# Casting ten of 32 weight chunks per expert to bf16 in DRAM during attention

**Profile.** The page is one execution under the profiler, slowest core; times in us unless marked ns, Lnnn a source line. Parts: engine busy times, 40 slices in busy tenths (PEclk is TensorE's granted clock), DMA queues, the critical chain, the costliest instruction groups (busy, mean ns, idle before and its releaser), DMA issues.

```text
span 2096.2 us, 29581 instructions; the slowest of 8 cores (2036.2 to 2096.2 us)
## 1 busy us (share of the span) xinstructions
PE 1702.8 (81%) x10195; PEld 892.3 (43%) x10195; DVE 631.3 (30%) x1368; ACT 553.5 (26%) x985; POOL 756.9 (36%) x771
## 2 busy tenths in 40 slices
PE   5888788898861018999999999999999999999710
PEld 2444344443431014545646645545445445455300
DVE  2434546455544321222221222231122222221122
ACT  0455443443510003302303203203114023032035
POOL 3011000000003255345656656655556555455100
PEclk9999999999875558999999999999999999999955
DMA  9666223131230047567988978989889889889256
GB/s 166 108 108 105 59 66 89 52 83 52 71 96 17 0 91 132 96 102 136 159 133 146 152 130 144 145 147 139 135 144 159 133 138 169 123 134 159 30 150 200
DMA packets 118431, 241.10 MB, mean 115 GB/s; under 512 B 49434, under 2 KB 58906, under 8 KB 117346
## 3 DMA queue, kind: packets, MB, share of 16 engines
q0 software_dynamic: 97632, 195.11, 57.0%
q1 hardware_dynamic: 20658, 44.10, 7.2%
HBM read 622.98 MB, written 43.59 MB: 318 GB/s over the span
## 4 chain that ended last, share of the span: by engine, by line
PE 71%; DMA 8%; DVE 7%; issue 6%; ACT 4%; another core or an unknown queue 2%; SPq 1%; DVEq 0%; ACTq 0%; POOL 0%; POOLq 0%
PE pb L745 28%; PE pb L770 27%; PE m L983 3%; DMA out<-yb 3%; PE m L994 3%; PE m L1089 2%; DMA x1s<-yb,toku 2%; PE o L1153 1%; DMA GR<-gates_d 1%; PE m L1017 1%; DMA lrb_s<-lrb 1%; PE m L1005 1%; PE pb L722 1%; DVE bloc L1353 1%
## 5 line engine op out<-in xcount | busy, mean ns | idle before, releaser
L745 PE MATMUL pb<-xT,ring 128*128 128x512 bf16 (+3 forms) x4096 | 586.9, 304 | 28.6 <-ACT hT L785 21.9
L770 PE MATMUL pb<-ring,hT 128*128 128x512 bf16 x2624 | 569.0, 379 | 5.3 <-issue 4.1
L785 ACT ACTIVATE hT<-pb,b1t 128x512 bf16<-128x512 f32 (+3 forms) x512 | 254.9, 532 | 865.6 <-PE pb L745 802.6
L745 PEld LDWEIGHTS pb<-xT,ring 128*128 128x128 bf16 x4096 | 348.5, 98 | 262.3 <-issue 42.2
L652 POOL DMA_INDIRECT ring<-w,widx x256 | 252.6, 987 | 398.2 <-PE pb L745 146.2
L770 PEld LDWEIGHTS pb<-ring,hT 128*128 128x128 bf16 x2624 | 256.1, 98 | 314.9 <-issue 8.7
L835 DVE COPY ring<-ring 128x2048 bf16<-128x2048 bf16 x256 | 179.8, 721 | 475.9 <-DMA ring<-w,widx 446.1
L661 POOL DMA_INDIRECT ring<-w,widx x256 | 264.6, 1034 | 87.6 <-issue 66.8
L1628 POOL DMA_DIRECT2D x1b<-x1t x16 | 8.5, 533 | 413.4 <-DVE x1t L1364 413.4
L1516 ACT ACTIVATE P<-sc 128x1024 bf16<-128x1024 f32 x96 | 97.6, 1017 | 118.8 <-PE sc L1136 118.6
L815 DVE TENSOR_SCALAR yb<-pb,ment 128x512 f32<-128x512 f32 x82 | 60.7, 750 | 185.1 <-PE pb L770 178.2
(11 more groups left out here) (186 smaller groups left out, 1267.3 us busy)
## 6 DMA issues: line engine op xcount, KB each, us to landing
x_in<-x_comb POOLq DMA_DIRECT2D x42, 256.0 KB, 6.0
x1t<-x_comb SPq DMA_DIRECT2D x16, 512.0 KB, 3.4
x1s<-x1t SPq DMA_DIRECT2D x16, 512.0 KB, 2.7
ring<-w,widx POOLq DMA_INDIRECT x512
yb<-x1s SPq DMA_DIRECT2D x16, 512.0 KB, 4.3
out<-yb SPq DMA_DIRECT2D x16, 512.0 KB, 4.9
xTc<-gates_d SPq DMA_DIRECT2D x16, 256.0 KB, 4.8
GR<-gates_d SPq DMA_DIRECT2D x16, 256.0 KB, 6.3
```

The costliest lines, as they stand in the source:

```text
L745: ins = e.matmul(PB[bk][:, 0:n], ring[s][:, j * 2048 + kc * 256 + fi * 128: j * 2048 + kc * 256 + fi * 128 + 128], xt[:, kc * 768 + col:kc ...
L770: ins = e.matmul(PB[bk][:, :], hT[:, ft * 768 + b * 128:ft * 768 + (b + 1) * 128], ring[b // XS[g]][:, j * 2048 + f4 * 512:j * 2048 + (f4 ...
L785: e.activation(hT[:, ft * 768 + col:ft * 768 + col + n], PB[2 + 2 * s + ft % 2][:, 0:n], AF.Gelu, bias=b1t[g % 2][:, s * 32 + ft:s * 32 + ...
```

**Old kernel.**

- median of 3 runs: 2076.08 us
- profiled execution: 2097.8 us, span 2096.2 us (core 1, the slowest; the others 2036.2 to 2088.4)
- PE busy: 1702.8 us (81%)
- DVE / ACT / POOL busy: 631.3 / 553.5 / 756.9 us
- GpSimd's DMA queue: 195.11 MB, 57.0% of 16 engines' span
- SyncE's DMA queue: 44.10 MB, 7.2%
- HBM read, written: 622.98 MB, 43.59 MB
- stages, about: attention to 645 us, lists and tables to 738, experts to 1990, last layernorm to the end

**Task.**

```python
# x: [4, 4096, 1024] float32
x = layernorm(x + attention(x))      # local window of 256, 64 pooled latents, gates, output projection
x = layernorm(x + experts(x))
# experts: 8 experts, top 2 of each token, weights normalised
h = gelu(einsum('bsd,edh->bseh', x, w1) + b1)          # hidden size 4096
expert_out = einsum('bseh,ehd->bsed', h, w2) + b2
out = (top_p[..., None] * take(expert_out, top_i)).sum(axis=2)
```

**Patch.** The first ten chunks of each of the 8 experts (80 of 256, all of them w1) are cast from float32 to bf16 by DRAM-to-DRAM DMAs on GpSimd's queue, four in each of the attention steps 12 to 31. The expert stage fetches these chunks from the bf16 copy, with index tables of their own (`wlow`), and waits for all 80 casts before its first weights. GpSimd's stores of `x1b` for tiles 0 to 11, and the loads of x tiles 40 and 41, are now issued inside this loop over the steps, which waits for the exponentials of the step before.

```diff
@@ -36,6 +36,9 @@
 TB = NT // NB
 C_IE, C_EB, C_J16, C_FR, C_P, C_TOK = 0, 8, 16, 32, 40, 41
 NCST = 57
+
+NCAST = 10
+CAST0 = 12
 
 NS = 32
 NX = 6
@@ -180,6 +183,8 @@
     out_ap = nc.dram_tensor("out", [2048, D], F32, kind="ExternalOutput").ap()
     x1s = nc.dram_tensor("x1s", [NTOK, D], F32).ap()
     x1b = nc.dram_tensor("x1b", [NTOK, D], BF16).ap()
+    w_low = nc.dram_tensor("w_low", [NE, NCAST, 128, 2048], BF16).ap()
+    w_low_rows = w_low.rearrange("e c p n -> (e c p) n")
     lists = nc.dram_tensor("lists", [NLIST, 2], F32).ap()
     gates_d = nc.dram_tensor("gates_d", [4, 32, 512], BF16).ap()
 
@@ -278,6 +283,7 @@
         rowi = alloc(es_ffn, "rowi", [128, 2 * NT], U32)
         bidx = alloc(es_ffn, "bidx", [128, 41], U32)
         widx = alloc(es_ffn, "widx", [128, 16], U32)
+        wlow = alloc(es_ffn, "wlow", [128, 16], U32)
         b1idx = alloc(es_ffn, "b1idx", [128, 16], U32)
         ment = alloc(es_ffn, "ment", [128, 82], F32)
         toku = alloc(es_ffn, "toku", [128, 41], U32)
@@ -288,7 +294,7 @@
         yb = [alloc(es_ffn, f"yb{i}", [128, D], F32) for i in range(6)]
         b1t = [alloc(es_ffn, f"b1t{i}", [128, 64], F32) for i in range(2)]
         b2_sb = alloc(es_ffn, "b2_sb", [8, D], BF16)
-        tb = alloc(es_ffn, "tb", [128, 288], F32)
+        tb = alloc(es_ffn, "tb", [128, 304], F32)
         tbig = alloc(es_ffn, "tbig", [128, 384], F32)
         fst = tb
         es_ffn.close()
@@ -320,6 +326,7 @@
         d_own = [sem(f"d_own{i}") for i in range(RD)]
         d_for = [sem(f"d_for{i}") for i in range(RD)]
         d_add = sem("d_add")
+        d_cast = sem("d_cast")
         d_b2 = sem("d_b2")
         d_z = [sem(f"d_z{i}") for i in range(5)]
         d_out = [sem(f"d_out{i}") for i in range(5)]
@@ -528,7 +535,7 @@
             def W(a, k):
                 return tb[:, a:a + k]
             T_n, T_q, T_mx, T_rp, T_fa, T_t, T_R = 0, 8, 16, 24, 32, 40, 48
-            T_bb, T_es, T_us, T_rb, T_wx, T_fo = 192, 208, 224, 240, 256, 272
+            T_bb, T_es, T_us, T_rb, T_wx, T_fo, T_wl = 192, 208, 224, 240, 256, 272, 288
             e.tensor_copy(W(T_n, 8), bank[:, TB * 8:TB * 8 + 8]).then_inc(v_tb, 1)
             nxt()
             big816 = tbig[:, 0:128].rearrange("p (a b) -> p a b", b=16)
@@ -582,9 +589,17 @@
             e.scalar_tensor_tensor(W(T_rb, 8), W(T_wx + 8, 8), -60000.0, W(T_fo, 8), ALU.add, ALU.mult).then_inc(v_tb, 1)
             nxt()
             e.tensor_scalar(widx[:, 8:16], W(T_rb, 8), 60000.0, None, ALU.add).then_inc(v_wx, 1)
+            e.tensor_scalar(W(T_wl, 16), W(T_es, 16), 128.0 * NCAST, cst[:, C_P:C_P + 1],
+                            ALU.mult, ALU.add).then_inc(v_tb, 1)
+            nxt()
+            e.tensor_copy(wlow[:, 0:8], W(T_wl, 8)).then_inc(v_wx, 1)
+            e.wait_ge(v_wx, 3)
+            e.scalar_tensor_tensor(W(T_rb, 8), W(T_wl + 8, 8), -60000.0, W(T_fo, 8), ALU.add, ALU.mult).then_inc(v_tb, 1)
+            nxt()
+            e.tensor_scalar(wlow[:, 8:16], W(T_rb, 8), 60000.0, None, ALU.add).then_inc(v_wx, 1)
             e.tensor_scalar(W(T_bb, 16), W(T_bb, 16), 128.0, -float(PADROW), ALU.mult, ALU.add).then_inc(v_tb, 1)
             nxt()
-            e.wait_ge(v_wx, 2)
+            e.wait_ge(v_wx, 4)
             e.scalar_tensor_tensor(W(T_rb, 16), W(T_es, 16), float(LSTR), W(T_bb, 16), ALU.mult, ALU.add).then_inc(v_tb, 1)
             nxt()
             e.tensor_tensor(W(T_rb, 16), W(T_rb, 16), W(T_us, 16), ALU.mult).then_inc(v_tb, 1)
@@ -649,20 +664,22 @@
             g, c, j = i // 32, i % 32, i % RD
             if i >= RD:
                 chunk_done(e, i - RD)
+            src, idx = (w_low_rows, wlow) if c < NCAST else (w_rows, widx)
             e.indirect_dma_start(
-                out=ring[0][:, j * 2048:(j + 1) * 2048], out_offset=None, in_=w_rows,
-                in_offset=bass.IndirectOffsetOnAxis(ap=widx[:, g:g + 1], axis=0),
+                out=ring[0][:, j * 2048:(j + 1) * 2048], out_offset=None, in_=src,
+                in_offset=bass.IndirectOffsetOnAxis(ap=idx[:, g:g + 1], axis=0),
                 element_offset=c * 128 * 2048).then_inc(d_own[j], 16)
 
-        def second_weights(e, i, last_row):
+        def second_weights(e, i, last_row, last_low):
 
             g, c, j = i // 32, i % 32, i % RD
             e.wait_ge(v_cp, i + 1)
+            src, idx, last = (w_low_rows, wlow, last_low) if c < NCAST else (w_rows, widx, last_row)
             e.indirect_dma_start(
-                out=ring[1][:, j * 2048:(j + 1) * 2048], out_offset=None, in_=w_rows,
-                in_offset=bass.IndirectOffsetOnAxis(ap=widx[:, 8 + g:9 + g], axis=0),
+                out=ring[1][:, j * 2048:(j + 1) * 2048], out_offset=None, in_=src,
+                in_offset=bass.IndirectOffsetOnAxis(ap=idx[:, 8 + g:9 + g], axis=0),
                 element_offset=c * 128 * 2048,
-                bounds_check=last_row, oob_is_err=False).then_inc(d_for[j], 16)
+                bounds_check=last, oob_is_err=False).then_inc(d_for[j], 16)
 
         def scatter_add(e, g, b):
             k = BO[g] + b
@@ -675,13 +692,15 @@
 
         def experts_gpsimd(e):
             last_row = e.to_reg(7 * 4096 + 127)
+            last_low = e.to_reg(7 * 128 * NCAST + 127)
             for b in range(NB_EARLY, NB):
                 route_gpsimd(e, b)
             for r in range(2):
                 e.wait_ge(d_sc[r], 16 * NT)
             e.wait_ge(v_bx, 16)
             meta_gather(e, 0)
-            e.wait_ge(v_wx, 3)
+            e.wait_ge(v_wx, 5)
+            e.wait_ge(d_cast, 16 * NE * NCAST)
             for i in range(3):
                 first_weights(e, i)
             for b in range(NBG[0]):
@@ -694,7 +713,7 @@
             for i in range(NCH):
                 if i + LA < NCH:
                     first_weights(e, i + LA)
-                second_weights(e, i, last_row)
+                second_weights(e, i, last_row, last_low)
                 g, c = i // 32, i % 32
                 if g and 10 <= c < 10 + 2 * NBG[g - 1] and c % 2 == 0:
                     scatter_add(e, g - 1, (c - 10) // 2)
@@ -1620,12 +1639,26 @@
             e.dma_start(x1b[2048:NTOK, :], zero_in).then_inc(d_padb, 16)
             emptied(e, ("gk",))
             e.dma_start(wo_t[:, :], wo_in).then_inc(d_wo, 16)
-            for t in range(NT):
-                if t == 4:
+            def x1b_store(t):
+                e.wait_ge(v_x1, t + 1)
+                e.dma_start(x1b[t * 128:(t + 1) * 128, :], x1t[t % 2][:, :]).then_inc(d_x1b[t % 2], 16)
+
+            def cast(n):
+                ex, c = divmod(n, NCAST)
+                e.dma_start(w_low[ex, c, :, :], w_in[ex, c, :, :]).then_inc(d_cast, 16)
+
+            for s in range(CAST0, NS):
+                e.wait_ge(s_ex, 3 * s)
+                if s == 19:
                     x_load(40)
                     x_load(41)
-                e.wait_ge(v_x1, t + 1)
-                e.dma_start(x1b[t * 128:(t + 1) * 128, :], x1t[t % 2][:, :]).then_inc(d_x1b[t % 2], 16)
+                t = out_tile_at(s - 1)
+                if t is not None:
+                    x1b_store(t)
+                for n in range(4 * (s - CAST0), 4 * (s - CAST0 + 1)):
+                    cast(n)
+            for t in range(12, NT):
+                x1b_store(t)
 
             e.wait_ge(v_lg, NT)
             for q in range(2):
```

**Outcome.** Change in run time: +9.1%.

The kernel became slower: 1.0913 times the time before (95% interval 1.0732 to 1.1095). The ratio leaves out runs in which one die was slowed, which happens to the kernel before as well; the plain median of 2339.74 us holds such runs.

A forecast was written before the change was run, and what follows sets the result against it. TensorE was taken to bound the kernel where the weights are used. Terms 4 + 10 + 7 + 8 - 8 gave +21 us, taken as +14 because contention may overlap slack: 2090 us, range 2062 to 2135.

The forecast's parts named there:

- That the experts gain next to nothing: Expert stage: TensorE, busy 1036.53 of 1060 us, bounds it; halving the read of ten chunks in 32 frees an unneeded queue.
- 8 us saved at the start of the experts: Start of the experts, tokens and first chunks on one queue: five half-size chunks shorten gaps of 14.28 and 8.58 us.
- 4 us for the tables: Index tables: a few more dependent VectorE steps at about 1.4 us each, +4 us.
- The size of a cast: Attention: a cast priced like a load, 3.2 us of all DMA engines; four per 19 us step add 0.68 to 0.25.
- 7 us for the gate loads under contention: Attention: gate loads take longer while sharing the DMA engines with the casts, +7 us.
- 10 us in the tail: Tail: x1b stores (3.67 us) and x reloads (3.15 us) on the chain, stores behind the last casts, +10 us.
- 8 us for two x tiles loaded later: Step 19's two x tiles load only after step 18's exponentials, behind its casts, +8 us.
- a backlog of casts that outlives attention: End of attention: casts still queued after it would instead give 2130 us; no separate chance given.

**Why the prediction was wrong.**

The forecast was 2090 us, in a range of 2062 to 2135 us, with a chance of 0.18 for slower by over 2%. The kernel came out at 1.0913 times before (1.0732 to 1.1095), 2264.48 us in its profiled run.

**The main cause.** 80 casts of a MiB from DRAM to DRAM, packed into 20 steps of attention, take about 80 x 4.1 = 328 us of all 16 DMA engines (an estimate from the 4.1 us measured below). The steps last about 20 x 19 = 380 us and their own transfers take a share of 0.25 to 0.30, so about 275 us are free. It does not fit, and while the engines are full, small transfers on which attention waits get through late. Above all these are the loads of the gates, the factors with which VectorE multiplies attention's outputs: VectorE waited 154 to 178 us for them on every core, 10 to 14 us before. Attention's last exponential moved from 579.4 to 759.8 us, mean of the cores. Without the casts, and all else kept, the kernel took 1.0118 times the time before (0.9966 to 1.027); with the casts and none of the cheaper fetches 1.0928 (1.0802 to 1.1054), against the change's 1.0913.

**That the experts gain next to nothing: right.** The forecast was that TensorE bounds the expert stage and that halving ten reads of 32 makes room nobody needs. On four cores of the change the stage lasts 1153 to 1155 us, and so it does on four cores of the kernel that has the casts but fetches every chunk as float32; the DMA share in it fell from 0.84 to 0.76.

**8 us saved at the start of the experts: not shown.** From VectorE's first copy of the combine weights, about the moment at which GpSimd starts to fetch for the experts, to the first expert matmul the cores took 44.2 us before and 40.9 us in the change, mean of eight. But without the casts, with every chunk fetched as float32, it was 40.7 us too. The gap of 14.28 us in the chain is 14.51 us now.

**4 us for the tables: smaller.** The forecast took 1.4 us for each dependent step of VectorE. Such steps occur, from 691 to 700 us of core 1 before, but where the tables of the weights are made a step follows the last within 0.1 to 0.5 us, and the added ones took 1.2 us in all (core 1, from 882.4 to 883.6 us of the change).

**The size of a cast: the first step that failed.** The prediction priced it at 3.2 us of all the DMA engines, from the expert stage's load of the same chunk to on-chip memory, added 0.68 to a share of 0.25, and said that it barely fits. Measured with 32 casts in quiet steps it is 4.1 us (share 0.52 instead of 0.26 over 500 us): four in a step of 19 us are a share of 0.86, and with 0.25 that is 1.11. It does not fit. A cast has its source and its destination both in DRAM, and HBM writes rose from 43.59 to 85.53 MB. The Trainium skill (HBM Reference, section "Specifications (TRN2)") gives about 358 GB/s for each of two cores that stream together; a cast of 1.57 MB in and out would by that take an estimated 4.4 us. The measured 4.1 us are 384 GB/s, 7% above it. That HBM is the limit was not tried here; only the 4.1 us are measured.

**7 us for the gate loads under contention: the step that failed most.** The forecast put 7 us on the loads of the gates for sharing the engines with the casts, and worked it out from no row. VectorE's wait for the gates rose from 12 to 170 us, mean of the cores, most of the 180 us by which attention ended later. While the casts' queue had packets, the two queues moved the same number, 222 against 223 in 30 us, and so the gates got 0.23 MB through while the casts' queue wrote 3.64 MB. As soon as it was empty, 763 packets of the gates passed in 6 us. The DMAs of a gate load landed after 5.4 to 5.8 us at the median of the cores before, and after 10.3 to 28.5 us now, at most 63.3. TensorE's clock adds a little: in a stretch of 16 us without one matmul it was granted 0.52, the level of 1.2 GHz, and over 200 to 560 us of core 1 0.82 instead of 0.91. The same 10195 matmuls were busy 1712.1 us on the slowest core instead of 1702.8.

**10 us in the tail and 8 us for two x tiles loaded later: not seen.** From the last exponential to the issue of the last x1b store, the bf16 copy of a finished tile, the cores took 53.0 us before and 52.0 us in the change. Without casts the new order of stores and tile loads moved the last exponential by -3.7 us, and TensorE waited 3.0 us in all for x tiles in the change (2.4 before). The reloads of x did get slower, in mid attention: VectorE waited 16.7 to 50.3 us for them, by core, where it was 1.9 us or less before. Nor was it a backlog of casts that outlives attention, which the forecast had held possible at 2130 us: on the slowest core the casts' queue moved nothing from 750 to 780 us, and the last exponential started at 767.3.

**Place or amount.** Both, and each has its run. 32 casts away from the gate loads: 1.0139 (1.0041 to 1.0237) times the time before, attention's end 3 us later. The same 32 beside them: 1.0435 (1.0221 to 1.0648), 82 us later. All 80 held back until the gates had landed: 1.071 (1.0564 to 1.0855), attention's end 100 us later instead of 180; the gate waits fell to 26.4 us on the slowest core, and those for the reload of x rose to 137.0 us. The DMA engines were 0.92 busy from 200 to 680 us of core 1, 442 us, close to the 460 us that 80 casts at 4.1 us and attention's own 132 us add up to (an estimate). So about 80 of the 180 us went with the collision with the gates, and about 100 stayed with the amount of casts, whichever transfer had to wait. All 80 in packets of 256 bytes: gate waits 92 to 108 us, 1.0685 (1.0566 to 1.0804), but 5.1 us per cast. How much of the 0.02 of ratio between this kernel and the change belongs to packet length stays open, as the intervals overlap.

**What to carry to other kernels.**

Before background transfers are put into a stage, add up their engine time, priced by a transfer of the same kind (DRAM to DRAM here 4.1 us, not the 3.2 us estimated for a load of the same bytes), and hold it against the time that stage leaves free; near the limit a small transfer on which a compute engine waits can become the path. Then look at which small transfers are waited for at once and how many packets they have: here a load of 64 packets for each DMA engine, beside a queue of long packets, lasted until that queue was empty. And ask first whether the stage that is to be relieved waits for DMA at all: here TensorE waited once for a weight chunk, for 4.7 us.

**What was not expected of the hardware.**

- A direct cast DMA of a contiguous MiB made only 16 data packets, 32 KB written each. Beside it another queue with packets of 1 KB moved as many packets (223 to 222 in 30 us), so the small queue had 3.4% of the engines' time beside 99.1%.
- Cutting the casts' rows into quarters of 1 KB made packets of 256 bytes, not of 1 KB, about 2048 per cast; the engine time per cast rose from 4.0 to 5.1 us (core 1, shares of 0.80 and 0.97 over 200 to 760 us, less the 132 us that attention's own transfers took before).
- The cores of one die need about 30 us longer from the last exponential to the first expert matmul (197 to 208 us against 170 to 172 before), and in the run of the change it was the other die (194 to 201 against 163 to 167). With the casts alone it was cores 0 to 3 again (187 to 203 against 168 to 171), so it isn't the casts' doing; the cause stays open.
